# First query by halves of its weights, last tokens loaded ahead of them, tail of the expert sum in column halves

### What does this kernel compute?

```python
mod = (_silu(L0_c) @ L0_wmod).reshape(L0_c.shape[0], 6, 1, -1)
sa, ca, ga, sb, cb, gb = (mod[:, 0], mod[:, 1], mod[:, 2], mod[:, 3], mod[:, 4], mod[:, 5])
...
h = _layernorm(x, axis=-1) * (1 + ca) + sa
x = x + ga * _L0_attn_ref(h, L0_attn_Wqkv, L0_attn_Wout)
h = _layernorm(x, axis=-1) * (1 + cb) + sb
x = x + gb * _L0_ffn_ref(h, L0_ffn_gate_w, L0_ffn_gate_proj_w, L0_ffn_up_proj_w, L0_ffn_down_proj_w)
return x
```

### What does the change do?

The load of the last tokens is issued ahead of the first query weights, and those come in two DMAs, one for each half `c` of the contracted width. `first_query` runs the four heads' products of half 0 when that half and the first half of `h_own` are there, and then those of half 1. The own tokens are transposed once, into `bank[0]` and `bank[1]`, where `h_own` is read from; the later loop starts at tile 1. The last two down products write two banks, 128 columns each; each half has its own add and its own store.

```diff
-        tail_bank = logit_bank
+        tail_bank = (logit_bank, gate_bank[0])
...
+            def load_wq_half(c):
+                half = slice(c * GH * P, (c + 1) * GH * P)
+                sp.dma_start(wqk[0][:, 0, half], wqk_in[0, 0, :, half]).then_inc((wq_half_loaded, wq_loaded[0])[c], 16)
...
-            load_wq(0)
             sp.dma_start(x_rest[:, KT - 2, :], x_in[:, (KT - 1) * DIM:KT * DIM]).then_inc(x_last_loaded, 16)
+            for c in range(DC):
+                load_wq_half(c)
             load_wk(0)
...
-            sp.wait_ge(y_done, 1)
-            sp.dma_start(y_out, y[:]).then_inc(stored, 16)
-            sp.wait_ge(stored, 16)
+            for half in range(DC):
+                cols = slice(half * P, (half + 1) * P)
+                sp.wait_ge(y_done, half + 1)
+                sp.dma_start(y_out[:, cols], y[:, cols]).then_inc(stored, 16)
+            sp.wait_ge(stored, 32)
...
-                nc.scalar.activation(h_own[:, c, :], bank[2 + c][:, 0:P], ACT.Identity, scale=cols_a[:, DC + c, 0:1],
+                nc.scalar.activation(h_own[:, c, :], bank[c][:, 0:P], ACT.Identity, scale=cols_a[:, DC + c, 0:1],
...
-            dve.wait_ge(down_done, EG)
-            nc.vector.tensor_tensor(y[:], tail_bank[:, 0:DIM], base[:], ALU.add).then_inc(y_done, 1)
+            for half in range(DC):
+                cols = slice(half * P, (half + 1) * P)
+                dve.wait_ge(tail_half_done, half + 1)
+                nc.vector.tensor_tensor(y[:, cols], tail_bank[half][:, 0:P], base[:, cols], ALU.add).then_inc(y_done, 1)
...
+            def first_query():
+
+                for c in range(DC):
+                    pe.wait_ge((wq_half_loaded, wq_loaded[0])[c], 16)
+                    pe.wait_ge(h_own_done, c + 1)
+                    for j in range(GH):
+                        last = nc.tensor.matmul(head_bank[:, j * P:(j + 1) * P], wq_of(0, c, j), h_own[:, c, :],
+                                                start=(c == 0 and j == 0), stop=(c == DC - 1), skip_group_check=True)
+                last.then_inc(q_ready, 1)
...
             for c in range(DC):
-                nc.tensor.transpose(bank[2 + c][:, 0:P], xn[:, 0, c * P:(c + 1) * P], ident[:]).then_inc(xt_own_ready, 1)
+                nc.tensor.transpose(bank[c][:, 0:P], xn[:, 0, c * P:(c + 1) * P], ident[:]).then_inc(xt_own_ready, 1)
             for _ in range(WARM_QUERY):
-                nc.tensor.matmul(bank[0][:, 0:P], ident[:], ident[:], start=True, stop=True)
-            query(0)
-            for t in range(KT):
+                nc.tensor.matmul(bank[4][:, 0:P], ident[:], ident[:], start=True, stop=True)
+            first_query()
+            for t in range(1, KT):
...
+            def contract_folded(n):
+
+                pe.wait_ge(down_gated, n - (EG - FOLDED) + 1)
+                pe.wait_ge(ht_done, n + 1)
+                pe.wait_ge(silu_done, EG - 1)
+                for half in range(DC):
+                    for k in range(FT):
+                        col = k * DIM + half * P
+                        last = nc.tensor.matmul(tail_bank[half][:, 0:P], ht[n % 2][:, k, :], down[n % PLACES][:, col:col + P],
+                                                start=(n == EG - FOLDED and k == 0), stop=(n == EG - 1 and k == FT - 1))
+                    if n == EG - 1:
+                        last.then_inc(tail_half_done, 1)
+                if n < EG - 1:
+                    last.then_inc(down_done, 1)
```

More of the change, by code:

```diff
@@ L210, in build_program @@
         wmod_b_loaded, router_loaded = sem("wmod_b_loaded"), sem("router_loaded")
+        wq_half_loaded = sem("wq_half_loaded")
         wq_loaded, wk_loaded = sems("wq_loaded", 2), sems("wk_loaded", 2)
@@ L231, in build_program @@
         v_half_ready, o_half_hi_done, o_half_lo_done = sem("v_half_ready"), sem("o_half_hi_done"), sem("o_half_lo_done")
+        tail_half_done = sem("tail_half_done")
         wo_scaled, x1_done, xt2_act_ready = sem("wo_scaled"), sem("x1_done"), sem("xt2_act_ready")
@@ L938, in query @@
                 pe.wait_ge(wq_loaded[g % 2], 16 * (g // 2 + 1))
-                if g == 0:
-                    pe.wait_ge(h_own_done, DC)
-                elif g < 3:
+                if g < 3:
                     pe.wait_ge(q_copied, g)
@@ L1211, in contract @@
             def contract(n):
-                folded = n >= EG - FOLDED
                 pe.wait_ge(down_loaded[n % PLACES], loads(n))
-                if folded:
-                    pe.wait_ge(down_gated, n - (EG - FOLDED) + 1)
                 pe.wait_ge(ht_done, n + 1)
-                dst = tail_bank if folded else down_bank
                 for k in range(FT):
-                    last = nc.tensor.matmul(dst[:, 0:DIM], ht[n % 2][:, k, :], down[n % PLACES][:, k * DIM:(k + 1) * DIM],
-                                            start=(n == EG - FOLDED and k == 0),
-                                            stop=(n in (EG - FOLDED - 1, EG - 1) and k == FT - 1))
+                    last = nc.tensor.matmul(down_bank[:, 0:DIM], ht[n % 2][:, k, :], down[n % PLACES][:, k * DIM:(k + 1) * DIM],
+                                            start=False, stop=(n == EG - FOLDED - 1 and k == FT - 1))
                 last.then_inc(down_done, 1)
+            def contract_folded(n):
[11 more added lines that the diff above has]
+                    last.then_inc(down_done, 1)
             for n in range(EG + LAG_D):
@@ L1235, in _ @@
                     contract_split(n - LAG_D)
+                elif LAG_D <= n < EG - FOLDED + LAG_D:
+                    contract(n - LAG_D)
                 elif n >= LAG_D:
-                    contract(n - LAG_D)
+                    contract_folded(n - LAG_D)
     return nc
```

### What did one profiled run look like?

One profiled execution on the slowest core, in us unless ns is written; L12 is line 12 of the kernel. 1 busy time (PEld: TensorE's weight loads), 2 busy tenths in 40 slices (PEclk: granted clock), 3 DMA queues, 4 the chain that ended last, 5 costly groups with the idle time before them and its releaser, 6 DMA issues.

```text
span 156.8 us, 3263 instructions; the slowest of 8 cores (155.5 to 156.8 us)
## 1 busy us (share of the span) xinstructions
PE 151.1 (96%) x957; PEld 138.9 (89%) x957; DVE 96.1 (61%) x217; ACT 94.0 (60%) x168; POOL 65.7 (42%) x51
## 2 busy tenths in 40 slices
PE   6889999999999999999999999999999999999993
PEld 6778988898998889988898898999999999999981
DVE  0235555982057720577259946699999999973331
ACT  3534655669285695856687165996888667622220
POOL 2111093399999599999999100000000000009000
PEclk9999999999999999999999999999999999999999
DMA  2999999999994000399995008999999200000000
GB/s 50 188 299 323 334 342 328 336 339 324 350 341 188 4 2 0 96 350 289 297 335 211 0 6 199 265 327 326 333 336 357 80 0 0 0 4 0 0 0 33
DMA packets 8048, 29.76 MB, mean 190 GB/s; under 512 B 992, under 2 KB 1504, under 8 KB 7520
## 3 DMA queue, kind: packets, MB, share of 16 engines
q1 hardware_dynamic: 7744, 29.30, 57.9%
q10 hardware_dynamic: 288, 0.26, 0.7%
HBM read 29.43 MB, written 0.13 MB: 189 GB/s over the span
## 4 chain that ended last, share of the span: by engine, by line
PE 89%; DMA 6%; DVE 1%; SPq 1%; issue 1%; POOL 0%; DVEq 0%; POOLq 0%
PE bank L1173 7%; PE bank L1182 7%; PE bank L1174 7%; PE bank L1219 6%; DMA x_rest<-x 6%; PE bank L921 5%; PE bank L919 5%; PE bank L920 5%; PE bank L1017 5%; PE bank L1016 5%; PE bank L1023 5%; PE bank L966 5%; PE bank L997 4%; PE bank L1039 3%; PE bank L950 3%; PE bank L1195 3%
## 5 line engine op out<-in xcount | busy, mean ns | idle before, releaser
L467 POOL TENSOR_TENSOR down<-down,gates 128x768 f32<-128x768 f32 x2 | 3.6, 1833 | 54.2 <-PE bank L1182 54.2
L692 DVE TENSOR_TENSOR gu_lo<-gu,we_hi 128x768 fp32r<-128x768 f32 x24 | 25.8, 1084 | 0.0
L538 ACT ACTIVATE we_hi<-gu 128x768 fp32r<-128x768 f32 x32 | 25.3, 848 | 0.0
L1173 PE MATMUL bank<-we_hi,h_hi 128*128 128x384 f32 x64 | 23.3, 364 | 0.0
L1174 PE MATMUL bank<-gu_lo,h_hi 128*128 128x384 f32 x64 | 21.6, 338 | 0.0
L877 DVE SCALAR_TENSOR_TENSOR hidden<-bank,routing,silu_g 128x96 f32<-128x96 f32 x64 | 15.7, 307 | 7.4 <-PE bank L1182 6.4
L397 POOL TENSOR_TENSOR probs<-probs,row_inv 128x512 f32<-128x512 f32 x16 | 16.3, 1045 | 4.7 <-DVE row_inv L715 4.6
L1182 PE MATMUL bank<-we_hi,h_lo 128*128 128x384 f32 x64 | 16.5, 338 | 0.0
L493 ACT ACTIVATE probs<-bank,neg_max 128x512 f32<-128x512 f32 x16 | 11.0, 687 | 7.5 <-DVE neg_max L710 7.5
L719 DVE TENSOR_TENSOR pt_lo<-bank,pt_hi 128x512 fp32r<-128x512 f32 x16 | 10.8, 688 | 7.5 <-ACT pt_hi L501 7.4
L419 POOL TENSOR_TENSOR gu_lo<-gu,we_hi 128x768 fp32r<-128x768 f32 x8 | 14.6, 1845 | 0.0
(11 more groups left out here) (139 smaller groups left out, 346.7 us busy)
## 6 DMA issues: line engine op xcount, KB each, us to landing
gu<-experts SPq DMA_DIRECT2D x16, 768.0 KB, 13.9
down<-experts SPq DMA_DIRECT2D x16, 384.0 KB, 13.8
wqk<-wqk SPq DMA_DIRECT2D x8, 512.0 KB, 10.2
wvo<-wvo SPq DMA_DIRECT2D x4, 1024.0 KB, 8.7
wmod_b<-wmod SPq DMA_DIRECT2D x1, 768.0 KB, 8.7
wmod_shift_a<-wmod SPq DMA_DIRECT2D x1, 256.0 KB, 5.6
wmod_scale_a<-wmod ACTq DMA_DIRECT2D x1, 256.0 KB, 5.8
x_rest<-x SPq DMA_DIRECT2D x1, 256.0 KB, 7.4
```

The source lines that it names most:

```text
L538: nc.scalar.activation(we_hi[n % EARLY][:, part, :], gu[n % PLACES][:, part, :], ACT.Copy).then_inc(we_hi_done[part], 1)
L692: nc.vector.tensor_tensor(gu_lo[n % PLACES][:, part, :], gu[n % PLACES][:, part, :], we_hi[n % EARLY][:, part, :].bitcast(F32), ALU.subtra ...
L1173: nc.tensor.matmul(bank_cols, h2_hi[:, c, :], we_hi[n % EARLY][:, part, cols], start=(c == 0), stop=False)
```

### How long did it take before?

| | |
|---|---|
| median of 3 runs | 158.33 us (158.17 to 158.9) |
| the profiled execution | 158.32 us |
| its span, slowest core | 156.8 us (the cores: 155.5 to 156.8) |
| PE busy | 151.1 us (96%), 957 instructions |
| PEld (weight loads) busy | 138.9 us (89%) |
| DVE busy | 96.1 us (61%) |
| ACT busy | 94.0 us (60%) |
| POOL busy | 65.7 us (42%) |
| granted TensorE clock | 9 tenths or more in all 40 slices of the span |
| DMA, first six slices (3.9 us each) | 50, 188, 299, 323, 334, 342 GB/s |
| store of `y`, issue to landing | 1.7 us |
| chain that ended last | PE 89%, DMA 6% |

### Did it help?

Change in run time: -0.4%.

With the change the kernel takes 158.12 us (median of 16 runs), the kernel before beside it 158.68 us (16 runs). The ratio is 0.996 with a 95% interval of 0.994 to 0.9979: a gain of about 0.6 us, real and small. A second comparison of the same two kernels gave 0.9961 (0.9943 to 0.9979). Forecast were 157.2 us against 158.33, which is a ratio of 0.993.

The account below looks back on a forecast made before the run. TensorE, busy for 96% of the span, was taken as the bound, so time off opening or tail comes off the end. Gains of 0.9 us (opening) and 0.2 (tail) sum to 1.1, from 158.33 to 157.2 us, range 156.7 to 158.1.

Parts of the forecast that it names:

- 0.9 us from the opening: Opening: last tokens ahead of query weights, weights in halves; first query-key product near 13.5 us, gain 0.85 to 1.0 us.
- 0.2 us for the tail: End of kernel: last add about 0.28 us instead of 0.42, last store 64 KB instead of 128; together 0.2 us.
- two branches meet: Before the first query-key product: normalised tokens (13.95 us) and scaled query copy (13.94) meet within 0.1 us; both must shorten.
- the branch that was forecast: Opening: second weight half lands near 11.6 us, eight products about 1.0, copy 0.60, hand-overs 0.2; query-key product near 13.5.
- The rival that would have made it slower: Queue and stores: 2 KB rows delay key weights past 14.5 us, stores do not overlap; 159.2 us; slower by over 0.5%: 0.05.
- The two stores that follow each other: Tail, part of the slower case: the two output stores run one after the other instead of overlapping; no separate size given.

### Why was the forecast half right?

The forecast took TensorE as the bound, and expected that an earlier first query-key product would come off the end in full. That holds nearly everywhere: whatever moved that product moved the end by as much, because the rest of the program took about the same from there: 142.4 us, and with the new tail 142.2, on single cores up to 142.6.

It expected 0.9 us from the opening: 13.5 us for the first query-key product instead of 14.34 on the slowest core. The mechanism is right. The tokens came off the critical chain, the query's first half was done before the second weight half landed, and with the opening's edits alone the mean span of the cores fell by 0.66 us (time ratio 0.995, interval 0.9914 to 0.9985). This is the main cause of the measured gain, and the whole of it as far as the runs can tell. Halving the weights made most of it: with the weights in one load instead of two, still behind the last tokens, the opening kept 0.24 of the 0.66, uncertain by 0.15.

The size is where the forecast's sum went wrong, in two terms: 0.9 us for the opening, where the mean core gained 0.66, and 0.2 us for the tail, where the time gained nothing. The first comes from the step "two branches meet" before the first query-key product. It followed one core and two branches, the tokens and the query weights. There is a third: the shift weights' landing (or, where that is early, the end of the warm-up products), then some 6 us of TensorE's own work up to that product. It cannot be seen on the slowest core before, where it had about 0.9 us to spare (its first modulation product started at 7.23 us, not at 8.1), but the change shortens it by only 0.38 us. And the landing varies over the cores and from one execution to the next: the latest of the 8 was at 7.4 us in the trace before, but between 7.9 and 8.3 us in six of the eight traces taken since with the loads in this order, whether the opening was changed or not. In a second trace of the full change all 8 cores ran on this branch, the slowest with the landing at 8.02 and the product at 14.10. With the second half of the weights not loaded at all one of the slowest cores still had the product at 14.00, from a landing at 7.92, and the mean span fell by only 0.1 us more. With the shift weights loaded ahead of the own tokens the time rose by 0.3 us, as the own tokens then came late: the loads ahead of the query's work count, though the bytes ahead of the query weights were the same. The time is that of the slowest of 8 cores, and the slowest after is not the core that was slowest before.

This share of the miss is shown on the mean of the cores, 0.66 us with an uncertainty of 0.15. On the slowest core the opening's edits gave 0.76 us, uncertain by 0.4, so 0.9 is not excluded there. Nor is the third branch alone: of the two slowest cores in each of the three traces with the changed opening and both halves loaded, four were held by this branch, three of them from the shift weights' landing and one from the end of the warm-up products at 7.79 us, and two by query weights, and with the second half not loaded the slowest core came out 0.4 us shorter, uncertain by as much. How the shortfall divides between the two stays open.

Two smaller errors lie on the branch that was forecast, on core 5 of the first trace after: the second weight half landed at 11.89 us instead of 11.6, and from its landing to the product it took 2.21 us, where 1.0 for eight products, 0.60 for the copy and 0.2 for hand-overs were allowed. The products took 1.14, and the hand-overs 0.46: 0.24 from the landing to the first product, 0.09 to the copy, 0.14 to the query-key product. The expected 13.5 became 14.10.

It expected 0.2 us from the tail. In the span this was right: 0.2 us on the cores. In the time it came to nothing, since the part of the time outside the slowest span grew from 1.55 to 1.76 us in all six kernels with products and adds in halves and in none of the three without. With the tail's edits alone the kernel took 1.0013 of the time before (0.9972 to 1.0054). Of what the forecast counted as the tail's gain, the shorter add (0.29 us instead of 0.42) was mostly used up by the products, which took 2.84 us instead of 2.75: the end of the last add came only 0.06 us earlier after the first query-key product. The rest lies behind the add: from its end to the end of the span it took 1.9 us on the slowest core instead of 2.1. That needs the first store sent early: with a single store behind both halves of the add the end came no earlier than before, and two stores issued together at the end, in the kernel before, cost 0.3 us of the span. The Trainium skill, page "DMA: Bandwidth & Descriptors", section "Anatomy of one DMA — SWDGE (gpsimd) path", says of a DMA issued by GpSimd that about 2 us of it are fixed. This store is issued by SyncE, and the trace agrees in kind: half the bytes took 1.6 us to land instead of 1.7.

The rival that would have made it slower, a queue slowed down by 2 KB rows until the key weights came after 14.5 us, did not happen: on the core where the second weight half came last the key weights landed near 13.1 us, close to the 13.2 of the forecast, a microsecond before their use. The two stores that follow each other do cost something, 0.3 us, but only where nothing overlaps them.

A last part of the miss is no mechanism, but the draw of the runs. The forecast started from 158.33 us, the median of three runs; sixteen runs of the same kernel gave 158.68. The predicted 157.2 lies 1.1 us under the one and 1.5 under the other.

### What carries over to other kernels?

Where the time is that of the slowest of several cores, read the opening of every core before pricing a shorter branch: the gain ends at the next branch of whichever core has a late landing, and that need not be the core that the page shows. A branch of an engine's own work has to be in the sum beside the loads, as first load that lands plus work behind it. And set the time beside the slowest span in every run: a gain in the span can be missing from the time.

### What was not expected of the hardware?

The second load of SyncE's queue landed late here, whichever of two it was. First in the queue, the own tokens (128 KB) landed 2.3 to 3.5 us after issue and the shift weights (256 KB) 2.8 to 3.4 us after; second in it, the shift weights took 3.7 to 6.8 us and the own tokens 4.6 to 6.4. Beside the second one the scale weights (256 KB) are loaded by another queue. For a DMA issued by GpSimd the Trainium skill, page "DMA: Bandwidth & Descriptors", section "Anatomy of one DMA — SWDGE (gpsimd) path", fits 2.0 us and the bytes at 436 GB/s. By that fit the two loads and the scale weights, 640 KB, would be there in an estimated 3.5 us. These are issued by SyncE and ScalarE, and the measurement decides: up to twice that in the opening of this kernel, where the page of the profile shows 50 and then 188 GB/s in the first two slices.

The landing of the same load varies over the 8 cores by 1.4 to 1.8 us in one execution (shift weights: 4.5 to 5.9 us after issue before, 4.9 to 6.5 and 4.7 to 6.5 in the two traces of the full change), while the 142 us behind the first query-key product vary by 0.1 on most cores and by 0.4 at most. Nearly all spread of the cores' spans comes from the opening.

A late landing can cost more than it is late. In the trace with the tail's edits alone the first query weights landed at 12.36 us on core 1, after TensorE had stood idle for 1.93 us. The granted clock was then 0.65 in the stretch from 12.6 to 14.8 us and 0.57 from 14.8 to 17.0, so partly its lower level of 1.2 GHz, and 1.00 again from 17.0. The query's products took 3.16 us instead of 2.02, and the query-key product started at 16.98, 4.6 us behind the landing. On core 3 of the same execution, after an idle time of 0.93 us and at a clock of 1.00, it started 3.1 us behind the landing. The forecast had no term for this; whether the change makes it rarer was not measured.

Time less slowest span is not the same for all kernels: the means of the kernels lie at 1.53 to 1.57 us or at 1.75 to 1.78, with single runs up to 0.13 away. It went with the products and adds in halves, 12 more matmul records (967 to 969 against 955 to 957), and not with the number of stores; why was not found.
